# Splitting the transposed frames straight out of PSUM, with three warm-up products and rewritten engine orders, in an audio-tower layer on eight cores

## The edit

The multiplication by g1 into a staging tile is gone. ScalarE reads each transposed block of at most 128 columns from PSUM and writes its high part with g1 as the activation's scale; VectorE reads the same block again and makes `block * g1 - high` in one instruction. So two and two instructions a tile become eight and eight, and a product waits for its block instead of its half. A PSUM bank of transposes is now free after the low parts. Three products of ones stand at TensorE's start instead of one. The output weight Wo comes in four transfers that each fill all 128 partitions, instead of four that each fill 32. Finally the orders of all five engines are rewritten; among others, the row vectors' transfer goes ahead of the bias column's, that column is turned after the first two products, and the first unit's gated sum stands inside the third tile's product.

```diff
-WARM_UPS = 1
+WARM_UPS = 3
...
+        def turned_block(j, k):
+            t, m = TILES[j]
+            return x_bank[j][k // HALF][:, k % HALF * P:k % HALF * P + m], slice(t, t + m)
...
             def load_wo():
                 sp.wait_ge(wqkv_lo_s, WQKV_PIECES)
-                for g in range(GROUPS):
-                    sp.dma_start(wo_raw[quadrant(g)], Wo[g * P:(g + 1) * P].rearrange("(e d) n -> d e n", d=HEAD)).then_inc(wo_here[g], 16)
+                by_head = Wo.rearrange("(g e d) n -> e g d n", e=PER, d=HEAD)
+                for e in range(PER):
+                    sp.dma_start(wo_raw[:, e, :], by_head[e]).then_inc(wo_here[e], 16)
...
             def x_product(j, k):
-                pe.wait_ge(x_lo_s, 2 * j + k // HALF + 1)
+                pe.wait_ge(x_lo_s, KX * j + k + 1)
...
             warm_up()
             x_turn(0, 0)
             x_turn(0, 1)
-            turn_qkv_bias()
             spread_row(0)
             spread_row(1)
             x_product(0, 0)
+            x_product(0, 1)
+            turn_qkv_bias()
             x_turn(1, 0)
             x_turn(1, 1)
-            x_product(0, 1)
-            fold_turn(0)
             x_product(0, 2)
-            x_turn(2, 0)
-            x_turn(2, 1)
             x_product(0, 3)
             x_product(1, 0)
             x_product(1, 1)
+            x_turn(2, 0)
+            x_turn(2, 1)
             x_product(0, 4)
+            fold_turn(0)
...
             x_product(2, 3)
+            unit_product(0)
+            turn_f_bias()
...
             def x_high(j, i):
-                act.wait_ge(x_scaled, 2 * j + i + 1)
-                nc.scalar.activation(x_half(x_hi, j, i), scaled_half(j, i), ACT.Copy).then_inc(x_hi_s, 1)
+                act.wait_ge(columns_here, 16)
+                act.wait_ge(x_turned, 2 * j + i + 1)
+                for k in range(i * HALF, (i + 1) * HALF):
+                    src, at = turned_block(j, k)
+                    mm = nc.scalar.activation(x_hi[:, k, at], src, ACT.Copy, scale=extra[:, k, 0:1])
+                mm.then_inc(x_hi_s, 1)
...
             load_columns()
+            load_row_vectors()
             load_qkv_bias()
-            load_row_vectors()
-            bias_high()
             extra_high()
+            x_high(0, 0)
             w_high(0)
-            x_high(0, 0)
+            w_high(1)
             x_high(0, 1)
             b_high()
-            w_high(1)
-            rows_evacuate()
+            bias_high()
             w_high(2)
             w_high(3)
...
-            def x_scale(j, i):
-                m = TILES[j][1]
-                dve.wait_ge(columns_here, 16)
-                dve.wait_ge(x_turned, 2 * j + i + 1)
-                if 2 * j + i >= 2:
-                    dve.wait_ge(x_hi_s, 2 * j + i - 1)
-                    dve.wait_ge(x_lo_s, 2 * j + i - 1)
-                src = x_bank[j][i].rearrange("p (k t) -> p k t", k=HALF)[:, :, 0:m]
-                g1 = extra[:, i * HALF:(i + 1) * HALF, 0:1].broadcast_to([P, HALF, m])
-                nc.vector.tensor_tensor(scaled_half(j, i), src, g1, ALU.mult).then_inc(x_scaled, 1)
-
             def x_low(j, i):
                 dve.wait_ge(x_hi_s, 2 * j + i + 1)
-                split_low(x_half(x_lo, j, i), scaled_half(j, i), x_half(x_hi, j, i)).then_inc(x_lo_s, 1)
+                for k in range(i * HALF, (i + 1) * HALF):
+                    src, at = turned_block(j, k)
+                    nc.vector.scalar_tensor_tensor(out=x_lo[:, k, at], in0=src, scalar=extra[:, k, 0:1],
+                                                   in1=x_hi[:, k, at].bitcast(F32), op0=ALU.mult, op1=ALU.subtract).then_inc(x_lo_s, 1)
...
+            ones_for_bias()
             own_blocks()
+            group_rows()
             statistics("x", 0)
-            bias_low()
-            ones_for_bias()
             aggregate("x", 0)
-            x_scale(0, 0)
             fold_columns(0)
-            x_scale(0, 1)
             extra_low()
             w_low(0)
+            fold_place(0)
             x_low(0, 0)
             x_low(0, 1)
+            bias_low()
+            b_low()
+            w_low(2)
             statistics("x", 1)
-            b_low()
-            angle_rows()
-            fold_place(0)
-            w_low(2)
-            x_scale(1, 0)
             aggregate("x", 1)
-            x_scale(1, 1)
             x_low(1, 0)
```

More of the change, by code:

```diff
@@ L164, in audio_tower @@
         probT = sb("probT", [P, 2, HEADS, Q])
-        x_staged = probT[:].rearrange("p i a q -> p i (a q)")
         row_max, row_sum, row_inv = sb("row_max", [P, 2, HEADS]), sb("row_sum", [P, 2, HEADS]), sb("row_inv", [P, 2, HEADS])
@@ L189, in audio_tower @@
             "columns_here", "gates_here", "rows_here", "bo_here", "qkv_bias_here", "tables_here", "out_stored"))
-        x_turned, x_scaled, x_hi_s, x_lo_s = map(sem, ("x_turned", "x_scaled", "x_hi_s", "x_lo_s"))
+        x_turned, x_hi_s, x_lo_s = map(sem, ("x_turned", "x_hi_s", "x_lo_s"))
         extra_hi_s, extra_lo_s, w_hi_s, y_acc = map(sem, ("extra_hi_s", "extra_lo_s", "w_hi_s", "y_acc"))
@@ L332, in _ @@
             load_w(1)
+            load_w(2)
             load_b()
             load_rows(1)
-            load_w(2)
-            load_tables()
+            load_w(3)
             load_rows(2)
-            load_w(3)
             load_w(4)
             load_gates()
+            load_tables()
             load_wqkv(0)
             load_wqkv(1)
-            load_wqkv(2)
             load_unit(0)
             load_unit(1)
+            load_wqkv(2)
             load_unit(2)
@@ L349, in _ @@
             load_unit(4)
-            load_output_bias()
+            load_unit(5)
             slot_values(0)
             slot_values(1)
-            load_unit(5)
+            slot_values(2)
+            load_output_bias()
             load_unit(6)
-            slot_values(2)
             slot_values(3)
@@ L403, in x_turn @@
                 if (j, i) == (1, 0):
-                    pe.wait_ge(x_scaled, 1)
+                    pe.wait_ge(x_lo_s, HALF)
                 elif (j, i) == (2, 1):
-                    pe.wait_ge(x_scaled, 3)
+                    pe.wait_ge(x_lo_s, KX + HALF)
                 for k in range(HALF):
@@ L418, in x_product @@
                     pe.wait_ge(rows_out, 1)
-                elif j == 1:
-                    pe.wait_ge(x_scaled, 2)
-                pe.wait_ge(x_lo_s, 2 * j + k // HALF + 1)
+                pe.wait_ge(x_lo_s, KX * j + k + 1)
                 w_split(pe, k)
@@ L465, in project @@
                     pe.wait_ge(bias_on_set, 1)
-                    pe.wait_ge(x_scaled, 2 * NT - 1)
+                    pe.wait_ge(x_lo_s, NT * KX - HALF)
                 elif j == 1:
@@ L588, in unit_product @@
                 if u == 0:
-                    pe.wait_ge(x_scaled, 2 * NT)
+                    pe.wait_ge(x_lo_s, NT * KX)
                 elif u >= 2:
@@ L625, in _ @@
             x_product(0, 7)
+            turn_angles()
             x_product(1, 2)
@@ L629, in _ @@
             y_fold(0)
+            fold_turn(1)
             x_product(1, 4)
             x_product(1, 5)
-            turn_angles()
-            fold_turn(1)
             x_product(1, 6)
             x_product(1, 7)
-            turn_f_bias()
+            x_product(2, 1)
             y_fold(1)
-            x_product(2, 1)
             x_product(2, 2)
             x_product(2, 3)
+            unit_product(0)
+            turn_f_bias()
             x_product(2, 4)
@@ L645, in _ @@
             h_turn(0)
+            unit_product(1)
             x_product(2, 7)
@@ L648, in _ @@
             project(0, 0)
+            h_turn(1)
             project(0, 1)
-            h_turn(1)
-            unit_product(0)
-            unit_product(1)
             project(1, 0)
@@ L657, in _ @@
             h_turn(2)
+            k_turn(1)
             scores(0)
-            k_turn(1)
             project(2, 0)
@@ L672, in _ @@
             unit_product(4)
-            unit_product(5)
             wo_tile(0)
             values(2)
-            unit_product(6)
+            unit_product(5)
             values(3)
@@ L680, in _ @@
             f_turn(0)
+            unit_product(6)
             unit_product(7)
@@ L810, in wo_high @@
             def wo_high(i):
-                for g in range(GROUPS):
-                    act.wait_ge(wo_here[g], 16)
+                for e in range(PER // 2 * i, PER // 2 * (i + 1)):
+                    act.wait_ge(wo_here[e], 16)
                 act.wait_ge(y_acc, NT)
@@ L852, in _ @@
             x_high(1, 0)
+            w_high(4)
             x_high(1, 1)
-            w_high(4)
             w_high(5)
+            rows_evacuate()
             w_high(6)
+            w_high(7)
             coef_high(0)
-            w_high(7)
+            gate_tanhs()
             x_high(2, 0)
             x_high(2, 1)
-            ident_high()
-            wqkv_high(0)
             sums_high()
@@ L865, in _ @@
             f_bias_high()
+            wqkv_high(0)
```

(120 more changed lines are left out.)

## The computation

```
x = x[:, :23*16, :].reshape(128, 23, 1024)          # 368 tokens a core
h = LN(LN(x, g1, b1) @ W + b, g2, b2)               # W 1024 x 512
# attention: 16 query heads, 4 key/value heads, rotary, causal mask
a = LN(h); Q, K, V = a@Wq+bq, a@Wk+bk, a@Wv+bv      # 512 -> 512, 128, 128
h = h + softmax(mask(rope(Q) rope(K)^T * s)) V @ Wo + bo
# feed forward: the weight is a gated sum over 4 bits
weight = einsum('oin,n->oi', sigmoid(p) - sigmoid(n), exps * sigmoid(mask)) * scale
h = h + LN(h) @ weight^T + clipped_rounded_bias
```

## The kernel as it stood

| what | value |
| --- | --- |
| time, median of 3 runs | 94.21 us (93.21 to 95.1) |
| the profiled execution | 93.32 us, span of its slowest core 91.4 us (cores 88.5 to 91.4) |
| busy in the span | PE 81.1, DVE 68.9, ACT 49.7, POOL 30.0 us |
| granted TensorE clock, slowest core | 1.00 in every stretch |
| 8.3 to 13.0 us | PE 4.18, DVE 4.45, ACT 3.02 us busy of 4.70 |
| 13.0 to 23.2 us | PE 9.97, DVE 9.65, ACT 8.00 us busy of 10.20 |
| 23.2 to 36.0 us | PE 12.57, DVE 12.32, ACT 5.97 us busy of 12.80 |
| 36.0 to 44.0 us | PE 7.64, DVE 7.49, ACT 5.60 us busy of 8.00 |
| 44.0 to 52.0 us | PE 6.88, DVE 6.69, ACT 4.95 us busy of 8.00 |
| 52.0 to 86.0 us | PE 33.24 us busy of 34.00 |
| first transposes of frames | start at 6.61 us, when the first rows of frames land |
| wait ahead of the bias column's split | 4.6 us on ACT, for a transfer that lands at 8.28 us; TensorE turns this column ahead of the first product |
| g1 into the staging tile (L1181) | six halves, 3.9 us of DVE |
| low parts of the frames (L1128) | six halves, 3.9 us of DVE (688 ns for 128x512) |
| high parts of the frames (L712) | six halves, 3.6 us of ACT (629 ns for 128x512) |

### Its profile

The page is one execution under the profiler, slowest core; times in us unless marked ns, Lnnn a source line. Parts: engine busy times, 40 slices in busy tenths (PEclk is TensorE's granted clock), DMA queues, the critical chain, the costliest instruction groups (busy, mean ns, idle before and its releaser), DMA issues.

```text
span 91.4 us, 2033 instructions; the slowest of 8 cores (88.5 to 91.4 us)
## 1 busy us (share of the span) xinstructions
PE 81.1 (89%) x708; PEld 60.1 (66%) x708; DVE 68.9 (75%) x163; ACT 49.7 (54%) x80; POOL 30.0 (33%) x60
## 2 busy tenths in 40 slices
PE   5317999998999997999996899999998999899980
PEld 2016548875667864995994699557573787578970
DVE  0016999899899999998895998788988755946330
ACT  0503846898508238965059993959693833832000
POOL 6700253250873542043350304502079702100000
PEclk9999999999999999999999999999999999999999
DMA  2799899970989739259999915859239000002041
GB/s 25 193 228 212 241 325 318 278 243 12 278 262 366 247 50 320 89 104 247 229 308 274 316 56 162 309 98 329 71 110 371 4 0 0 0 0 79 29 172 57
DMA packets 13718, 16.03 MB, mean 175 GB/s; under 512 B 1079, under 2 KB 11431, under 8 KB 13708
## 3 DMA queue, kind: packets, MB, share of 16 engines
q1 hardware_dynamic: 13416, 15.87, 59.2%
q10 hardware_dynamic: 292, 0.03, 0.3%
HBM read 14.96 MB, written 0.75 MB: 172 GB/s over the span
## 4 chain that ended last, share of the span: by engine, by line
PE 53%; DVE 21%; ACT 9%; DMA 8%; issue 4%; POOL 1%; ACTq 0%; DVEq 0%; POOLq 0%
DMA qkv_bias<-in_qkv_bias 8%; PE s_bank L368 5%; PE s_bank L370 5%; PE s_bank L369 5%; PE wide L370 5%; PE wide L369 5%; PE wide L368 5%; DVE stats L1070 4%; PE unit_bank L595 4%; DVE wqkv_lo L1128 4%; PE wide L388 4%; PE s_bank L525 3%; ACT norm L704 2%; DVE h L1206 2%; PE wide L541 2%
## 5 line engine op out<-in xcount | busy, mean ns | idle before, releaser
L368 PE MATMUL s_bank<-weights,acts 128*128 128x512 f32 (+1 forms) x24 | 11.0, 458 | 0.2 <-DVE weights L1128 0.2
L370 PE MATMUL s_bank<-weights,acts 128*128 128x512 f32 (+1 forms) x24 | 9.7, 404 | 0.0
L369 PE MATMUL s_bank<-weights,acts 128*128 128x512 f32 (+1 forms) x24 | 9.7, 403 | 0.0
L368 PE MATMUL wide<-weights,acts 128*128 128x512 f32 (+2 forms) x24 | 8.6, 360 | 0.0
L370 PE MATMUL wide<-weights,acts 128*128 128x512 f32 (+2 forms) x24 | 8.6, 357 | 0.0
L369 PE MATMUL wide<-weights,acts 128*128 128x512 f32 (+2 forms) x24 | 8.5, 356 | 0.0
L949 POOL TENSOR_TENSOR q_stage<-row_stage,with_sin 128x256 f32<-128x256 f32 (+1 forms) x6 | 4.4, 736 | 11.4 <-DVE with_sin L1254 11.4
L369 PE MATMUL wide<-wqkv_lo,hT_hi 128*128 128x384 f32 (+1 forms) x24 | 8.1, 337 | 0.0
L370 PE MATMUL wide<-wqkv_hi,hT_lo 128*128 128x384 f32 (+1 forms) x24 | 8.1, 337 | 0.0
L368 PE MATMUL wide<-wqkv_hi,hT_hi 128*128 128x384 f32 (+1 forms) x24 | 8.1, 336 | 0.0
L1070 DVE BATCH_NORM_STATS2 stats<-row_stage 128x6 f32<-128x512 f32 (+1 forms) x6 | 3.8, 678 | 4.2 <-DMA row_stage<-in_x_rows 4.2
(11 more groups left out here) (180 smaller groups left out, 217.3 us busy)
## 6 DMA issues: line engine op xcount, KB each, us to landing
unit_stage<-in_ffn_units SPq DMA_DIRECT2D x2, 1024.0 KB, 9.4
q_stage<-in_ffn_units SPq DMA_DIRECT2D x2, 1024.0 KB, 8.2
row_stage<-in_ffn_units SPq DMA_DIRECT2D x2, 1024.0 KB, 5.9
w_stage<-in_ffn_units SPq DMA_DIRECT2D x2, 1024.0 KB, 7.7
w_stage<-in_W SPq DMA_DIRECT2D x3, 512.0 KB, 11.4
w_stage<-in_Wqkv SPq DMA_DIRECT2D x3, 512.0 KB, 5.2
row_stage<-in_x_rows SPq DMA_DIRECT2D x2, 512.0 KB, 8.3
w_stage<-in_Wo SPq DMA_DIRECT2D x4, 256.0 KB, 5.9
```

The lines of the kernel that those rows point to most:

```text
L368: nc.tensor.matmul(bank, lh, rh, start=first, stop=False)
L369: nc.tensor.matmul(bank, lh, rl, start=False, stop=False)
L370: return nc.tensor.matmul(bank, ll, rh, start=False, stop=last)
```

## Expected

TensorE was taken to bound the kernel through its first product's start, pace and gaps, with VectorE just as full from 8.3 to 44 us. Gains of 2.0 + 0.7 = 2.7 us took 94.2 to 91.5 us, range 89.8 to 93.9.

## On the chip

New time over old: 1.152, so slower.

| | kernel before | changed kernel |
| --- | --- | --- |
| time, median | 93.98 us (93.21 to 95.1) | 108.41 us (107.86 to 110.65) |
| ratio to before | | 1.152, 95% interval 1.137 to 1.167 |
| profiled execution | 93.32 us, span 91.4 us | 107.86 us, span 106.1 us (cores 99.7 to 106.1) |
| granted TensorE clock by core | 0.997 to 1.00 | 0.934 to 0.967 |
| PE, DVE, ACT, POOL busy | 81.1, 68.9, 49.7, 30.0 us | 85.3, 71.6, 53.0, 28.4 us |

A forecast was written before the change was run, and what follows sets the result against it.

The forecast's parts named there:

- The step that failed: Output weight: Wo arrives sooner, shrinking ScalarE's 4.4 us wait and TensorE's 0.9 us gap behind the queries.
- my 0.7 us: Later part of the kernel: gain counted for Wo arriving sooner, with the gated sum moved into a full stretch.
- The claim that TensorE hardly stops: From 15 to 86 us TensorE works with about 3 us of gaps; first product's start, pace and gaps set the end.
- My strongest way to the slower side: ScalarE's 2.3 us extra work and delayed low parts of W stall TensorE: 96.3 us; slower by over 2% given 0.06.
- the faster pace for the spread rows: Start: three products of ones keep TensorE working until the frames land, so about 1.7 us less there.
- the first product near 11 us: Start: first product begins near 11 us instead of 13, with VectorE's splits then the limit.
- 2.0 us up to the end of the first tile's product: Start: gain taken up to the end of the first tile's product, which both engines carry on.
- The relief of VectorE: Splits: VectorE loses multiplications of 3.9 us; low parts cost 5.3 to 6.5 us against 3.9; net gain 1.3 to 2.5 us.
- the lower bound: Splits: the 24 small low parts were estimated at 0.22 to 0.27 us from small PSUM reads; 0.22 is the low end.

## Review

### Why the prediction was wrong

I forecast 91.5 us, faster by 2.7 us; the kernel took 108.4 us against 94.0, outside the range and on the other side.

**The main cause is the form of Wo's transfers, which I had put down as a gain.** The step that failed is the one that said: Wo, arriving over all partitions, arrives sooner, so that ScalarE's wait of 4.4 us for it and TensorE's gap of 0.9 us behind the queries shrink. In the changed kernel the last quarter landed 14.35 us after its issue, against a median of 5.9 us before. ScalarE waited 9.8 us for it, and TensorE stood still for 3.1 and 4.0 us behind that. From 43.2 to 49 us, right behind Wo's issue, the DMA share was 0.22 to 0.29 and the rate 81 to 109 GB/s. That one edit, made in the kernel before, took it from 94.0 to 104.0 us (ratio 1.102) and gave TensorE a gap of 8.4 to 9.3 us on every core; undoing it in the changed kernel took that from 108.4 to 101.1 us. With the rows of Wo laid out evenly in memory, so that all 128 partitions are still filled but the source is 128 even rows, the share was 1.00 once Wo and the loads behind it moved, ScalarE's wait for Wo was 1.5 us, and the time 102.2 us. So what counts is the layout of the source, four groups of 32 rows here, and not how many partitions the transfer fills. The Trainium skill, page "DMA: Bandwidth & Descriptors", section "Why a DMA increments its semaphore by 16 and not by 1", says that the number of engines is the largest up to 16 that divides the slowest dimension of both sides, which makes four here; the measured share, about a quarter, agrees.

**The second cause is the new order of the loads on SyncE's queue, which I did not look at.** Attention's values go to their slots by 18 small copies, on the same queue as the bit planes of the feed-forward weight. The old order was nine copies, units 5 and 6 of the bit planes, nine copies, unit 7. The new one is unit 5, then 14 copies in a row, which kept the queue busy for 13.6 to 17.7 us, then unit 6 and only then the last four copies. In the changed kernel TensorE waited for these last copies on every core, 1.3 to 5.9 us. With the old order put back, and the old transfers of Wo, that wait was at most 0.6 us and the time went from 101.1 us (ratio 1.074) to 98.9 us (1.043). In the kernel before, the new order alone cost 4.4% (ratio 1.044): there it was unit 6 that came late, and TensorE waited up to 5.1 us for its tanh. The three parts, each alone in the kernel before, add 10.2% (Wo), 4.4% (the queue) and 1.1% (the splits by block), 15.7% together, against 15.2% measured for the whole. That the sum comes out is a bookkeeping check, not a proof: the other orders were not run by themselves, and neither was the gated sum that I had moved for part of my 0.7 us.

**The claim that TensorE hardly stops was right for before and did not carry over.** Before, TensorE had about 3 us of gaps from 15 to 86 us. In the changed kernel it stood still three times on the slowest core, for 3.1, 4.0 and 4.2 us, and behind the second and the third gap its granted clock fell from 2.4 to 1.2 GHz: products of 0.23 us took 0.43 us. The mean clock of the cores was 0.934 to 0.967. So a wait can cost more than its length. With the new transfers alone, the gap of 9.3 us on the slowest core was followed by a stretch from 54 to 60 us at a clock of 0.50. My strongest way to the slower side priced stalls of the splits at 96.3 us and had neither a late transfer nor the clock in it.

**The start: the steps held, the sum did not.** I expected the faster pace for the spread rows (they took 1.90 us instead of 3.41) and the first product near 11 us (10.54). From that I took 2.0 us up to the end of the first tile's product, which both engines would carry on. Its sums were read 0.3 us earlier on the slowest core, and over the eight cores at 22.3 us in the median, against 21.9 us before: nothing was gained. TensorE was not what set that stretch; VectorE was, and TensorE waited 1.8 us for it ahead of the first product alone. With one product of ones instead of three the kernel with the old transfers took 101.3 us, against 101.1 with three.

**The relief of VectorE was mis-sized.** I gave the low parts 5.3 to 6.5 us and the high parts 5.9 us; the rows I had named have 0.27 us for the one, and none at the 0.22 us of the lower bound. They took 6.5 and 6.8 us, so VectorE saved 1.3 us, the low end, and ScalarE paid 3.2 us instead of 2.3. Besides, three steps of VectorE that ran beside a GpSimd subtraction in the changed kernel took 1.24, 1.81 and 1.38 us instead of 0.17, 0.68 and 0.69, 2.9 us in all, more than was saved. With nothing but the splits by block, the kernel before went to a ratio of 1.011 (1.003 to 1.018): splitting straight out of PSUM is no gain even by itself. The first tile's sums came at 22.8 us there, against 21.9 us, and on half of the cores one of these steps was held up beside GpSimd as well (1.17 to 1.25 us instead of 0.17).

**What is left.** With the even rows, the queue's old order and the last piece of the projection weights split earlier, so that Wo is issued from 38.3 to 39.8 us instead of 39.1 to 41.7, the kernel took 96.7 us (ratio 1.019, 1.007 to 1.030), its two fastest executions 95.0 and 96.2 us against 97.5 and 98.5 without that last step. The late release is therefore part of the rest; the kernel before issued Wo still earlier, from 36.0 to 38.2 us. How the remaining 2% divide between the splits, the steps of VectorE that are held up beside GpSimd and the other orders stays open; the hold-up was read from traces and not tried by itself.

### What to carry to other kernels

Before a transfer is reshaped, look at the shape of both sides, the outermost dimension first: 128 partitions filled from four groups of rows moved at 81 to 109 GB/s here; with even rows, Wo and the loads behind it moved at 247 GB/s. Where the profile shows one engine nearly full, ask what the new order does to the queue that feeds it, as small copies ahead of a large load delay it by their issue times. And price a gap of the matrix engine with the slower clock behind it, not by its length alone.

### What the runs showed of the hardware

- Transfers to 128 partitions whose source has an outermost dimension of four kept about a quarter of the DMA engines busy, in two kernels: a share of 0.22 to 0.29 in the changed one, 0.20 to 0.27 in the kernel before with these transfers.
- VectorE's copy of 112x6 elements took 1.24 us when a GpSimd subtraction on SBUF had started 0.04 us ahead of it, and 0.17 us where none ran. It ended within 0.02 us of that subtraction. The Trainium skill, page "SBUF — State Buffer", section "SBUF: two separate sides", says that the two engines share a pair of ports under an exclusive lock; the two timeline rows agree. Four low parts that read PSUM took 1.07 us although a GpSimd subtraction started halfway through them, no more than the 1.04 to 1.13 us elsewhere.
- The cores of one chip can spread widely on one program: in one execution of the changed kernel with the old transfers, the core with the shortest gaps (1.5 us) had a span of 89.8 us at a clock of 0.997, and one with gaps of 3.0 and 3.4 us had 98.6 us at 0.965. The kernel before spread from 88.5 to 91.4 us.
